# Unread 512-column products on TensorE during the layer norms of a two-layer transformer kernel

**Profile.** One profiled execution on the slowest core, in us unless ns is written; L12 is line 12 of the kernel. 1 busy time (PEld: TensorE's weight loads), 2 busy tenths in 40 slices (PEclk: granted clock), 3 DMA queues, 4 the chain that ended last, 5 costly groups with the idle time before them and its releaser, 6 DMA issues. The chain is left out here.

```text
span 654.2 us, 12914 instructions
## 1 busy us (share of the span) xinstructions
PE 588.0 (90%) x4869; PEld 400.1 (61%) x4869; DVE 492.0 (75%) x978; ACT 361.4 (55%) x709; POOL 176.8 (27%) x288
## 2 busy tenths in 40 slices
PE   2989999998969999994898999999999995999995
PEld 2745555554848888883774444444444463788995
DVE  5587888984657866638478899999999478889734
ACT  3326676775246344434121788788878846055652
POOL 4303555555111322214230011111212100316730
PEclk9968998997969999997898799999999996989998
DMA  4524554642330111100170235353442143305531
GB/s 172 63 35 62 84 81 78 91 74 62 70 116 30 50 48 48 49 1 0 66 87 11 23 53 71 45 68 53 66 56 67 41 138 125 134 1 170 169 80 66
DMA packets 25224, 45.89 MB, mean 70 GB/s; under 512 B 11168, under 2 KB 16144, under 8 KB 24016
## 3 DMA queue, kind: packets, MB, share of 16 engines
q1 hardware_dynamic: 20880, 37.93, 29.0%
q0 software_dynamic: 4288, 7.20, 3.9%
HBM read 24.17 MB, written 7.83 MB: 49 GB/s over the span
## 5 line engine op out<-in xcount | busy, mean ns | idle before, releaser
L497 ACT ACTIVATE probs<-ps 128x512 f32<-128x512 f32 x448 | 213.3, 561 | 74.0 <-PE ps L381 73.6
L357 PE MATMUL ps<-k_stack,q_stack 62*128 62x512 f32 x448 | 171.1, 457 | 5.7 <-DVE row_max L583 2.3
L381 PE MATMUL ps<-q_stack,k_stack 64*128 64x512 f32 x448 | 161.9, 439 | 9.8 <-ACT probs L497 6.1
L583 DVE TENSOR_REDUCE row_max<-ps 128x1 f32<-128x1024 f32 x128 | 150.1, 1215 | 11.2 <-PE ps L357 11.1
L381 PEld LDWEIGHTS ps<-q_stack,k_stack 64*128 64x128 f32 x448 | 77.1, 192 | 83.1 <-ACT probs L497 64.4
L396 PE MATMUL ps<-probs,v_ones 128*32 128x256 f32 (+7 forms) x2048 | 118.8, 349 | 3.4 <-POOL probs L544 3.1
L580 DVE CUSTOM_DVE_ANT_0 y_sums<-ps,wide_mask 128x1024 f32<-128x1024 f32 (+7 forms) x128 | 91.6, 755 | 20.1 <-PE ps L357 18.8
L357 PEld LDWEIGHTS ps<-k_stack,q_stack 62*128 62x128 f32 x448 | 78.4, 196 | 31.0 <-DVE row_max L580 12.4
L396 PEld LDWEIGHTS ps<-probs,v_ones 128*32 128x32 f32 x2048 | 52.0, 111 | 47.5 <-issue 16.9
L544 POOL TENSOR_SCALAR_AFFINE_SELECT probs<-probs 128x128 f32<-128x128 f32 x128 | 40.1, 317 | 68.9 <-ACT probs L497 67.1
L927 POOL TENSOR_TENSOR w_chunk_l_m<-y_sums,w_chunk_h_m 128x512 fp32r<-128x512 f32 (+1 forms) x24 | 24.1, 1025 | 96.0 <-ACT w_chunk_h_m L999 88.8
(11 more groups left out here) (225 smaller groups left out, 1126.3 us busy)
## 6 DMA issues: line engine op xcount, KB each, us to landing
y_sums<-in_w_experts SPq DMA_DIRECT2D x8, 1024.0 KB, 4.8
y_sums<-in_w_chunks SPq DMA_DIRECT2D x12, 384.0 KB, 3.0
q_stack<-part_rows SPq DMA_DIRECT2D x32, 128.0 KB, 3.4
k_stack<-part_rows SPq DMA_DIRECT2D x32, 128.0 KB, 4.0
head_sums<-sums POOLq DMA_DIRECT2D x28, 128.0 KB, 2.0
q_stack<-part_rows SPq DMA_DIRECT2D x32, 64.0 KB, 4.0
k_stack<-part_rows SPq DMA_DIRECT2D x32, 64.0 KB, 4.0
q_stack<-max_rows SPq DMA_DIRECT2D x128, 2.0 KB
```

What stands on the lines that cost most here:

```text
L357: mm = pe.matmul(scores_bank(s, a, b), stack("q_stack", h, slice(0, TOP))[:, qt * P:(qt + 1) * P], stack("k_stack", h, slice(0, TOP))[:, a ...
L381: pe.matmul(bank(at % 3, 0, b - a), stack("k_stack", h, slice(0, SIDE))[:, kt * P:(kt + 1) * P], stack("q_stack", h, slice(0, SIDE))[:, a: ...
L497: act.activation(probs[:, t % 4, a:b], bank(at % 3, 0, b - a), ACT.Exp).then_inc(exp_done, 1)
L583: dve.tensor_reduce(row_max[:, h % 2, qt:qt + 1], scores_bank(s, 0, end), AX.X, ALU.max).then_inc(scores_free, 1)
```

**Old kernel.**

| what | value |
|---|---|
| runs (us) | 659.02, 653.21, 656.76; median 656.76 |
| profiled execution, its own time | 656.07 us |
| its span, first to last instruction | 654.2 us |
| mean granted clock of PE | 0.935 |
| PE busy in the span | 588.0 us (90%), 4869 matmuls |
| DVE / ACT / POOL busy | 75% / 55% / 27% |

**Computes.**

```python
x = layernorm(x + attention_0(x))   # causal, 16 heads of 16
x = layernorm(x + mixture_0(x))     # 8 experts, top 2, and a gated shared part
x = layernorm(x + attention_1(x))   # rotary, not causal
x = layernorm(x + mixture_1(x))     # 4 experts, capacity 256 tokens each
```

**Patch.**

`NormStage` gets `keep_warm(pe, n)`: n matmuls of 512 columns, weights and moving data from `wa_h`, into PSUM bank 0; nothing reads their result. `NormStage.tensor` gets an argument `first`, and places such products:

- three for each tile t from `first` to 6, each three behind a wait for `step` = 2t + 2; `first` is 4 in the attentions and 0 in `mixture_0`
- four behind the transposes of bank n = 1
- three behind a wait for `high` = 3 and three behind a wait for `high` = 4

Both mixtures get two such products ahead of the router's products; in `mixture_1` these write to bank 6 and read `xt_h`, and the local function that issues them moves up.

```diff
-            norm.tensor(pe)
+            norm.tensor(pe, 4)
...
-    def tensor(self, pe):
+    def keep_warm(self, pe, n):
+
+        for _ in range(n):
+            pe.matmul(self.mem["ps"][:, 0:HALF], self.mem["wa_h"][:, 0, 0:P], self.mem["wa_h"][:, 0, 0:HALF], start=True, stop=True)
+
+    def tensor(self, pe, first):
+        for t in range(first, NT - 1):
+            pe.wait_ge(self.step, 2 * t + 2)
+            self.keep_warm(pe, 3)
         for n in range(4):
             k, g = n % 2, n // 2
             self.wait_normed(pe, 4 * (g + 1))
...
             mm.then_inc(self.turned, 1)
+            if n == 1:
+                self.keep_warm(pe, 4)
+        for n in range(2, 4):
+            pe.wait_ge(self.high, n + 1)
+            self.keep_warm(pe, 3)
...
+            norm.keep_warm(pe, 2)
             router.products(pe)
             up(0, 0)
...
-            norm.tensor(pe)
+            norm.tensor(pe, 0)
...
+            def keep_warm(n):
+
+                for _ in range(n):
+                    pe.matmul(bank(UP), xt[0][:, 0, 0:P], xt[0][:, 0, 0:HALF], start=True, stop=True)
+
+            keep_warm(2)
             router.products(pe)
             router.turn(pe)
```

More of the change, by code:

```diff
@@ L1327, in _ @@
         def _(pe):
-            router.products(pe)
-            router.turn(pe)
             def keep_warm(n):
@@ L1334, in keep_warm @@
                     pe.matmul(bank(UP), xt[0][:, 0, 0:P], xt[0][:, 0, 0:HALF], start=True, stop=True)
+            keep_warm(2)
+            router.products(pe)
+            router.turn(pe)
             def row(e):
```

**Effect.** Change in run time: -0.77%.

The changed kernel takes 0.9923 of the time of the kernel before, with a 95% interval of 0.9900 to 0.9946, over 20 runs of each: medians 649.99 and 655.32 us. That is 5.0 us less, between 3.5 and 6.6. Forecast were 3.3 less (653.5, from 648.8 to 658.3); the time lies in the range, and the change within the 1% that stood at 0.81. Of the 3.5 us between 653.5 and 649.99, 1.4 belong to the kernel before, whose median over 20 runs is 655.32 and not the 656.76 of the three runs that the forecast started from. The interval is 0.23% wide either way, so that a change of 0.77% is told from none; the forecast had taken 1% for that. Disturbed executions are left out of the ratio. The profiled execution took 649.85 us with a span of 648.1, and the mean granted clock of PE rose from 0.935 to 0.966.

A forecast was written before the change was run, and what follows sets the result against it. PE's clock falls to half around three norm passages, slowing second transposes, next functions' first products and twelve unread products. Gains 2.2 + 1.1 + 0 = 3.3 us give 652.8 as profiled, 653.5 on the median, range 648.8 to 658.3.

The forecast's parts named there:

- Passage 1: End of attention(0) to `up`: held clock gains 0.58 at the second transposes, 1.56 at the router, 0.1 at `up`; 2.2 us.
- PE then reaches the meeting about 0.2 later: End of each norm: three products after `high` = 4 take 0.85, DVE's last low part 0.69; cost 0.2, from 0 to 0.3.
- a sign of being wrong: Passage 1: PE's last products ending well behind DVE's line 773 would show the prediction wrong.
- Passage 3: End of attention(1) into mixture_1: 0.58 from second transposes, 0.5 from the twelve unread products; 1.1 us, from 0.6 to 1.7.
- the half that I took, 0.5: Line 1409 behind the twelve unread products in mixture_1: up to 1.09 at full clock; 0.5 taken, ends 0 and 1.09.
- Passage 2: End of mixture_0 into attention(1): clock still falls, late transposes against faster later work; 0 us, from -2.3 to +3.5.
- The sign that I had named: Passage 2: a clock of 0.50 around the second transposes would show the prediction right.
- to 310.5 instead of 308.40, when the second set could start: 2.1 later: Passage 2: six products, eight transposes and four products at half speed take 6.2 us, delaying the second transposes by 2.1.
- That the bursts don't hold the clock: All passages: bursts of three hold the clock nowhere, added products run at half speed; 8.5 slower, 665.3; chance 0.06.
- Rival (b): Passage 2: the clock falls and isn't back in time; +3 there, 656.5; chance 0.18.
- The transposes-only rule under (b): Passage 2: transposes don't count as busy for the clock in the same way, so it would go this way more often.
- Rival (a): Passage 2 holds too and line 1409 comes in time: 2.3 and 0.6 more, 650.6; chance 0.22.

The follow-up runs named there:

- passage 3 alone: Changed kernel with the added products only at the end of attention(1) and ahead of mixture_1's router; 0.9987 of the kernel before.
- passage 1 alone: Changed kernel with the added products only at the end of attention(0) and ahead of mixture_0's router; 0.9962 of the kernel before.
- passage 2 alone: Changed kernel with the added products only in the norm of mixture_0, ahead of attention(1); 0.9980 of the kernel before.
- none behind the copies: Changed kernel without the six products behind the waits for `high`, after ACT's copies of the second transposes; 0.9914 of the kernel before.
- three behind the first copy: Changed kernel with three products behind ACT's first copy of the second transposes and none behind the second; 0.9939 of the kernel before.
- the short products: Changed kernel with the same added matmuls and waits, each moving 16 columns instead of 512; 1.0023 of the kernel before.
- the filled version: Changed kernel with three products behind ACT's first copy only, nine more around line 737's gap, and more in mixture_1's router gaps; 0.9885, again 0.9887 of the kernel before.

**Why the prediction was right.**

**Passage 1, 2.2 forecast, 1.83 measured.** The mechanism was as told. From the last statistics to DVE's last low part 6.67 us became 5.96: 0.71 gained for a forecast 0.78. The router to the first product of `up`: 3.40 became 1.86, 1.54 for 1.56 and 0.1. The mis-sized term is "PE then reaches the meeting about 0.2 later": it is 0.43. I counted three products behind `high` = 4 from that signal on, but ACT's two copies come 0.54 apart while three products take 0.69, so that the second three queue behind the first, and six run in one piece for 1.66 us. What DVE does after the first signal takes 1.29, and the difference is 0.37; the rest is the two products ahead of the router, 0.07. That PE's last products end 0.39 us behind DVE is a mild form of what I had named as a sign of being wrong.

**Passage 3, 1.1 forecast, 1.30 in the first profile and 0.72 in the second.** The second transposes gave 0.72 of 0.78, the meeting cost 0.46 of a forecast 0.2. Whether the twelve unread products are through in time depends, as the forecast said, on whether the clock falls in the gap ahead of them: it held in the first profile, with 1.16 gained from the router to the comparison, and fell in the second one and in passage 3 alone, with 0.59 and 0.58 gained. So the half that I took, 0.5, is about what is left when the clock does fall; the lower end of 0 was not seen. And a part of this gain is not the change's alone: without passage 3's products, in passage 1 alone, the clock came back early enough for the same (10.74 us from the router to the comparison, against 11.80 before and 10.64 in the changed kernel).

**Passage 2, 0 forecast, 0.8 to 1.4 measured.** That the clock would fall in the gap of line 737 and return before `attention(1)` was right in all five profiles with these products ahead of the second transposes (the changed kernel twice, passage 2 alone, none behind the copies, three behind the first copy). The sign that I had named, a clock of 0.50 around the second transposes, did not come: they ran at the full clock in all five. The step that was mis-sized is the queue at half speed, "to 310.5 instead of 308.40, when the second set could start: 2.1 later": in the changed kernel it is 1.2 (3.84 - 2.66) and 0.6, in the three others 1.2, 1.1 and 2.0. I let all six products of tiles 5 and 6, the first transposes and the four products run at half. That happened once, with three behind the first copy. Elsewhere the clock was low for about 3.4 us only: behind the six in the first profile (from 303.4), within them in passage 2 alone (302.9) and in the kernel with none behind the copies (301.0), from ahead of them in the second profile (301.3). What came in exchange was as priced: from the first unit's first product to the first score 24.25 us became 22.57, 1.68 for 1.7, and the first product came 0.86 later against the last `down` product (310.49 - 294.25 = 16.24, before 312.53 - 297.15 = 15.38).

**The sum.** The stretches of all profiles with a passage's products as in the change against all without (the short products left out) have means of 13.09 against 14.76, 38.75 against 39.93, and 25.70 against 26.44: 1.67, 1.18 and 0.73, together 3.6. Timed is 5.0, from 3.5 to 6.6. So the forecast of 3.3 was near what the three passages show, but in part by luck: passage 1 was forecast 0.5 too high, passage 3 0.4 too high and passage 2 1.2 too low, by the mis-sized queue. Of the 1.4 us between stretches and times, 0.4 may lie in S4, whose mean is 63.40 in the two profiles of the changed kernel and 63.76 in the four of kernels without passage 3's products; the rest stays open, and it is within the interval.

**The rivals.** That the bursts don't hold the clock is refuted by the windows of passages 1 and 3, and the same matmuls with 16 columns did not hold it. Rival (b), a clock that isn't back in time in passage 2, did not come in five profiles; nearest to it is three behind the first copy, where it was back at 306.1, 0.1 ahead of the second transposes. The queue in front of these is there, but costs 0.6 to 2.0 and was more than paid back. The transposes-only rule under (b) did not decide: in passage 2 there were products between the transposes, and after them the clock was back. Rival (a), all three held, is what the filled version turned into a kernel: 7.4 us less than the kernel before (0.9887), where I had priced it at 6.2, with 0.2 lost at each meeting, of which three products behind the first copy leave at most 0.1.

**What to carry to other kernels.**

Unread products that keep TensorE's clock up are worth what the work behind the low clock costs on the path, and each burst needs a wait that places it where another engine still has something to do. Fill the longest idle stretch first: three products on either side of 2.4 us of idle time did not hold the clock there in five profiles, nine more in it did in all four. Count the last burst against the engine that ends the stage, with signals that come closer together than a burst is long, since the burst ends in the meeting of the engines.

**What was not expected.**

- The clock falls at other places from one execution of the same kernel to the next: the start of passage 1 moved from 173.5 to 181.1 us over the profiles of these kernels, ahead of any edit. One pair of profiles compares whole times badly: the 6.1 us between the spans held 0.9 of chance and 1.2 of a fall that also comes in the changed kernel. Stretches compare better, but one of 25.62 without any products shows that they too need several profiles.
- The small operation of line 737 (128 x 4) takes 0.16 us in the changed kernel's passage 1 and 2.22 in its passage 2, while a 6.77 us operation of POOL (line 951) runs beside it. It makes the gap in which the clock falls. In every one of the 14 profiles the small operation ends 0.01 to 0.03 us behind the one of POOL, and takes 2.13 to 2.27. That it waits for POOL is what this suggests; no run took either away.

```profile
180.10 0.16 DVE L737 SCALAR_TENSOR_TENSOR shift_a<-mv_a,rstd_a 128x4 f32<-128x4 f32 x1
...
293.58 6.77 POOL L951 TENSOR_TENSOR wa_l<-y_sums,wa_h 128x3072 fp32r<-128x3072 f32 x1 [9.08 <-ACT wa_h L1056]
298.14 2.22 DVE L737 SCALAR_TENSOR_TENSOR shift_m<-mv_m,rstd_m 128x4 f32<-128x4 f32 x1
```
